# Two-batch transformer block stack: unrolled item lists in place of stage-by-stage loops

**Profile.** The page is one execution under the profiler, slowest core; times in us unless marked ns, Lnnn a source line. Parts: engine busy times, 40 slices in busy tenths (PEclk is TensorE's granted clock), DMA queues, the critical chain, the costliest instruction groups (busy, mean ns, idle before and its releaser), DMA issues. The chain is left out here.

```text
span 705.5 us, 14549 instructions
## 1 busy us (share of the span) xinstructions
PE 571.8 (81%) x4743; PEld 360.2 (51%) x4772; DVE 493.3 (70%) x1269; ACT 404.7 (57%) x859; POOL 133.9 (19%) x221
## 2 busy tenths in 40 slices
PE   1717699999999999882247889999999999999962
PEld 1403334333333433332125668777777777777751
DVE  7578987777868768246868468676767676767736
ACT  2420276776777667772114377666666666666732
POOL 9620113122131322423680000000000000000004
PEclk9967999999999999997559599999999999999985
DMA  2088355172443604000120000000000000000002
GB/s 74 0 293 249 89 124 127 43 164 47 118 92 73 165 3 96 3 1 16 23 96 1 9 1 8 7 7 6 6 7 6 6 6 6 6 6 6 1 1 60
DMA packets 26756, 36.23 MB, mean 51 GB/s; under 512 B 5220, under 2 KB 13028, under 8 KB 26724
## 3 DMA queue, kind: packets, MB, share of 16 engines
q1 hardware_dynamic: 26724, 35.82, 20.0%
HBM read 22.55 MB, written 7.34 MB: 42 GB/s over the span
## 5 line engine op out<-in xcount | busy, mean ns | idle before, releaser
L554 ACT ACTIVATE probs<-PS 128x512 f32<-128x512 f32 (+1 forms) x304 | 158.6, 579 | 83.7 <-PE PS L614 77.3
L508 DVE TENSOR_REDUCE neg<-PS 128x1 f32<-128x640 f32 (+7 forms) x176 | 172.6, 1026 | 47.8 <-PE PS L602 47.2
L599 PE MATMUL PS<-k,q 128*128 128x512 bf16 (+3 forms) x371 | 97.1, 338 | 27.4 <-DVEq L493 16.8
L482 POOL TENSOR_SCALAR_AFFINE_SELECT probs<-probs 128x128 f32<-128x128 f32 (+2 forms) x176 | 61.5, 350 | 213.0 <-ACT probs L554 207.7
L614 PE MATMUL PS<-q,k 128*128 128x512 bf16 (+3 forms) x368 | 93.4, 325 | 3.5 <-ACT probs L554 1.7
L1350 ACT ACTIVATE pr<-pr,nmin 128x160 f32<-128x160 f32 x256 | 86.5, 418 | 16.8 <-DVE nmin L1254 16.8
L632 PE MATMUL PS<-probs,vb 128*32 128x512 f32 (+3 forms) x768 | 81.8, 498 | 3.9 <-POOL probs L482 3.1
L1254 DVE CUSTOM_DVE_ANT_0 pr<-PS,mw 128x160 f32<-128x160 f32 x240 | 62.1, 320 | 14.5 <-PE PS L1407 10.1
L847 POOL TENSOR_TENSOR xs<-xs,w_bias 128x1024 f32<-128x1024 f32 x4 | 9.3, 2338 | 326.8 <-DVEq L828 326.8
L599 PEld LDWEIGHTS PS<-k,q 128*128 128x128 bf16 x384 | 33.6, 100 | 68.3 <-DVE neg L508 34.6
L614 PEld LDWEIGHTS PS<-q,k 128*128 128x128 bf16 x384 | 30.9, 97 | 58.2 <-ACT probs L554 48.9
(11 more groups left out here) (184 smaller groups left out, 845.5 us busy)
## 6 DMA issues: line engine op xcount, KB each, us to landing
q<-q_dram SPq DMA_DIRECT2D x48, 192.0 KB
k<-k_dram SPq DMA_DIRECT2D x16, 576.0 KB
k_dram<-parts SPq DMA_DIRECT2D x6, 768.0 KB, 8.5
vb<-va SPq DMA_DIRECT2D x8, 512.0 KB
q_dram<-parts SPq DMA_DIRECT2D x2, 768.0 KB, 5.8
xs<-in_L_attn_a_x_dram SPq DMA_DIRECT2D x2, 512.0 KB, 4.6
out_dram<-xs SPq DMA_DIRECT2D x4, 256.0 KB, 2.3
hw<-bhT SPq DMA_DIRECT2D x14, 64.0 KB, 1.8
```

The lines of the kernel that those rows point to most:

```text
L482: pool.affine_select(out=v, in_=v, compare_op=ALU.is_ge, fill=zero, base=0, pattern=[[0, nh], [1, P]], channel_multiplier=-1).then_inc(mas ...
L508: dve.tensor_reduce(neg[:, par, h0:h0 + nh, t], src, X, ALU.max, negate=True).then_inc(max_drained, 1)
L554: act.activation(probs[:, at % PROB_SLOTS, 0:nh * w], PS[:, 4 + at % SCORE_BANKS, 0:nh * w], ACT.Exp).then_inc(exped, 1)
L599: mm = pe.matmul(PS[:, bank, at:at + ws], q1[:, par, h, P * t:P * (t + 1)], k1[:, par, h, s0:s0 + ws], start=True, stop=not last)
```

**Old kernel.**

| what | value |
|---|---|
| median of 3 runs | 706.87 us (706.84 to 707.54) |
| the profiled execution | 707.24 us, its span 705.5 us |
| PE, DVE, ACT, POOL busy | 571.8, 493.3, 404.7, 133.9 us |
| HBM read, written | 22.55 MB, 7.34 MB |
| instructions | 14549 |

**Computes.**

```python
x = x + _L0_attn_a_ref(_layernorm(x), W, b)          # 16 heads of 8, full causal attention over 1024 rows
x = x + _L0_ffn_ref(_layernorm(x), weight_q, weight_scale, bias)     # rows quantised to int8, one 128x128 matmul
x = x + _L0_attn_b_ref(_layernorm(x), norm_w, w_q, w_k, w_v, w_out, scorer_w, scorer_b)
x = x + _L0_ffn_ref(_layernorm(x), weight_q, weight_scale, bias)

def _L0_attn_b_ref(...):                              # 16 heads of 64, windows of 128 rows, 32 picked rows
    h = x * rsqrt(mean(x * x) + EPS) * norm_w
    ll = einsum('bhnqd,bhnkd->bhnqk', qw, kw) * scale     # own window, causal
    scores = (einsum('bsd,do->bso', h, scorer_w) + scorer_b)[..., 0]
    _, idx = top_k(scores, 32)
    lg = einsum('bhsd,bhgd->bhsg', q, kg) * scale         # keys of the 32 picked rows
    attn = softmax(concatenate([ll, lg]))
    o = attn_window @ vw + attn_picked @ vg
    return x + einsum('bse,ed->bsd', o, w_out)
```

**Patch.** All loops are gone. A Python table gives each item of work a planned time, and the items are sorted into one straight list for each engine. The 8 steps of the first attention now run batch 0's four head groups first, and then batch 1's. Batch 0's middle chain (`f` items) stands between batch 1's attention steps, and batch 1's chain between batch 0's window steps. The second `ffn` is done in quarters (`g` items), each when its four tiles are done. The first attention stores and loads its parts by head groups, without the threefold copy of k in DRAM. One stack in SBUF serves both maxima and scores, where there were two, and three stacks rotate. The square roots of the middle chain and of the second `ffn` are replaced by a bit guess and three Newton steps on POOL. The products with the picked rows' values take 64 contraction rows where they took 128 with zeros, and outputs are turned back at the end of each attention step.

```diff
+STEP_A, STEP_B = 30.0, 16.5
+MAX_START, STEP_START = 40.0, 62.0
+F_STRETCH = (1.35, 1.3)
...
+F_DVE = [("st1", 0.0), ("rq1", 2.5), ("hl1", 3.0), ("sz", 7.0), ("zm", 8.5), ("cl", 10.3), ("rd", 11.2),
+         ("ac0", 17.5), ("ac1", 20.0), ("st2", 24.0), ("rq2", 26.0), ("xn", 29.5), ("hn", 31.0), ("sv0", 39.0), ("sv1", 41.5)]
+F_DVE += [(f"t{'mir'[i % 3]}{i // 3}", 43.0 + 1.3 * i) for i in range(11)]
+F_DVE += [("ix", 57.5), ("pk", 60.0), ("oh", 61.0), ("lt", 63.0), ("vm0", 69.5), ("vm1", 72.0)]
...
+def f_time(b, offset):
+    base = gather_time(GROUPS * (b + 1) - 1) + 3.5
+    if b == 1:
+        base = END_A + 3.0
+    return base + offset * F_STRETCH[b]
...
+def pe_order():
+
+    items = []
+    for q in range(STEPS_A):
+        items += [(max_time(q, k), "a", "max", (q, k)) for k in range(NM + 1)]
+        items += [(score_time(q, u), "a", "score", (q, u)) for u in range(NU)]
+        items += [(weigh_time(q, g), "a", "weigh", (q, g)) for g in range(NG)]
+        items.append((gather_time(q), "a", "gather", (q, 0)))
+    items += f_items(F_PE) + g_items(G_PE) + local_items(B_PE) + first_projections(0.0)
+    return ordered(items)
...
+def better_root(pool, chain, out, y, t, a):
+
+    chain(pool.tensor_tensor(a, y, y, ALU.mult))
+    chain(pool.tensor_tensor(a, a, t, ALU.mult))
+    chain(pool.tensor_scalar(a, a, -0.5, 1.5, ALU.mult, ALU.add))
+    return pool.tensor_tensor(out, y, a, ALU.mult)
...
-    stacks = [sb(name, [P, 2, QUAD, SEQ], BF16) for name in ("q1", "k1", "q2", "k2")]
...
+        qst = [mem.at(f"qst{i}", at_s[i], [P, QUAD, SEQ], BF16) for i in range(STACKS)]
+        kst = [mem.at(f"kst{i}", at_s[i] + 8 * K, [P, QUAD, SEQ], BF16) for i in range(STACKS)]
...
+                for side, dram in enumerate((q_dram, k_dram)):
+                    sp.dma_start(dram[i, g].rearrange("c d h t -> (d h) c t"),
+                                 parts[32 * g:32 * (g + 1), side, :, i]).then_inc(stored[i][g], 16)
...
-                for r in range(4):
-                    pe.matmul(half(r), vg[:, par, g, r], pgT[:, g], start=g % 2 == 0 and r < 2, stop=False, skip_group_check=True)
...
+                for g in range(4):
+                    for r in (0, 2, 1, 3):
+                        two = slice(HD_B * (r // 2), HD_B * (r // 2 + 1))
+                        pe.matmul(out_of(s, g, r), vg[i][two, g, r], pgT[two, g], start=g == 0, stop=False, skip_group_check=True)
...
-            with pe.Fori(1, TILES - 1) as i:
-                step(i, 0)
-                step(i, 1)
-            step(TILES - 1, 0)
-            step(TILES - 1, 1)
+            for what, name, at in PE_ORDER:
+                if what == "f":
+                    between(name, at)
+                elif what == "g":
+                    last(name, at)
```

More of the change, by code:

```diff
@@ L55, with start_a @@
 MASKED = [u for u, x in enumerate(PROB_UNITS) if DIAG[x[0]]]
[L58 to L65, removed]
+PROB_SLOTS = NU // 2
+SCORE_LAG, WEIGH_LAG, TURN_LAG = 0.04, 0.07, 0.08
+MAX_AHEAD = 3
+STEP_A, STEP_B = 30.0, 16.5
+MAX_START, STEP_START = 40.0, 62.0
+F_STRETCH = (1.35, 1.3)
+def start_a(q):
+    return STEP_START + STEP_A * q
@@ L66, in order_of_step, with start_b, probability_times @@
+END_A = start_a(STEPS_A) + 8.0
+PROLOGUE_B = 12.0
+START_B = END_A + PROLOGUE_B
+def start_b(s):
+    return START_B + STEP_B * s
+def probability_times():
+    cols = [PROB_GROUPS[g][3] * n for g, _, n in PROB_UNITS]
+    total, at, scores, done = sum(cols), 0, [], []
+    for c in cols:
+        scores.append(at / total + SCORE_LAG)
         at += c
         done.append(at / total)
-    for g in range(NG):
-        items.append((done[UNITS_OF[g][-1]] + SCORE_LAG + WEIGH_LAG, 1, "weigh", g))
+    weighs = [done[UNITS_OF[g | 1][-1]] + SCORE_LAG + WEIGH_LAG for g in range(NG)]
@@ L84 @@
[L84 to L94, removed]
+    maxima = []
+    for k in range(NM + 1):
+        x = (sum(widths[:k]) - sum(widths[:MAX_AHEAD])) / sum(widths) + (1 if k < MAX_AHEAD else 0)
+        maxima.append(x * (1 - TURN_LAG) + (TURN_LAG if k == NM or k < MAX_AHEAD else 0))
+    return scores, weighs, maxima
@@ new lines, with max_time, score_time @@
+SCORE_AT, WEIGH_AT, MAX_AT = probability_times()
+def max_time(q, k):
+    if q == 0 or (q == 1 and k < MAX_AHEAD and False):
+        widths = [P * (t + 1) * n for t, _, n in MAX_UNITS]
+        return MAX_START + (STEP_START - MAX_START - 1) * sum(widths[:k]) / sum(widths)
+    if k < MAX_AHEAD:
+        return start_a(q - 2) + STEP_A * MAX_AT[k] if q >= 2 else STEP_START - 0.5 + 0.1 * k
+    return start_a(q - 1) + STEP_A * MAX_AT[k]
+def score_time(q, u):
+    return start_a(q) + STEP_A * SCORE_AT[u]
@@ new lines, in local_items, with first_projections @@
+def local_items(table):
+    items = []
+    for s in range(-1, STEPS_B):
+        for name, offset in table:
+            at = s + AHEAD_B.get(name[0], 0)
+            if name in ("g", "out"):
+                at = s
+            if s < 0 and not name[0] in "sen":
+                continue
+            if at < STEPS_B and not (name in PROJECTIONS and at < 2):
+                items.append((start_b(s) + offset if s >= 0 else START_B - PROLOGUE_B + offset, "b", name, at))
+    return items
+def first_projections(lag):
+    return [(start_a(STEPS_A - 1) + 9.0 + 1.3 * (6 * s + n) + lag, "b", name, s) for s in range(2) for n, name in enumerate(PROJECTIONS)]
@@ new lines, in f_items, with g_items, ordered @@
+def f_items(table):
+    return [(f_time(b, offset), "f", name, b) for b in range(BATCH) for name, offset in table]
+def g_items(table):
+    return [(g_time(n, offset), "g", name, n) for n in range(QUARTERS) for name, offset in table]
+def ordered(items):
+    return [x[1:] for x in sorted(items, key=lambda x: x[0])]
+def pe_order():
+    items = []
+    for q in range(STEPS_A):
[5 more added lines that the diff above has]
+    return ordered(items)
@@ new lines, in dve_order, with act_order @@
+def dve_order():
+    items = []
+    for q in range(STEPS_A):
+        items += [(max_time(q, k) + 0.6, "a", "max", (q, k)) for k in range(NM)]
+        items.append((max_time(q, NM - 1) + 0.61, "a", "parts", (q, 0)))
+        items.append((max_time(q, NM) + 0.6, "a", "rows", (q, 0)))
+        items.append((gather_time(q) + 0.6, "a", "divide", (q, 0)))
+    return ordered(items + f_items(F_DVE) + g_items(G_DVE) + local_items(B_DVE))
+def act_order():
+    items = []
+    for q in range(STEPS_A):
+        items += [(score_time(q, u) + 0.5, "a", "exp", (q, u)) for u in range(NU)]
+        items += [(copy_time(q, c), "a", "copy", (q, c)) for c in range(2)]
+    return ordered(items + f_items(F_ACT) + g_items(G_ACT) + local_items(B_ACT) + first_projections(0.9))
@@ new lines, in pool_order @@
+def pool_order():
+    items = []
+    for q in range(STEPS_A):
+        items += [(score_time(q, u) + 1.1, "a", "mask", (q, u)) for u in MASKED]
+        items.append((gather_time(q) + 3.0, "a", "add", (q, 0)))
+    return ordered(items + f_items(F_POOL) + g_items(G_POOL))
+PE_ORDER, DVE_ORDER, ACT_ORDER, POOL_ORDER = pe_order(), dve_order(), act_order(), pool_order()
+RING = {}
+for _what, _name, _at in PE_ORDER:
+    if _what == "a" and _name in ("max", "gather"):
+        RING[_name, _at] = len(RING)
@@ new lines, with unit_before, place @@
+SCORE_BANK = {(q, u): 4 + (q * NU + u) % (3 if q < GROUPS else 2) for q in range(STEPS_A) for u in range(NU)}
+def unit_before(q, u):
+    n = q * NU + u
+    return max((m for m in range(n) if SCORE_BANK[divmod(m, NU)] == SCORE_BANK[q, u]), default=None)
+LAST_IN_BANK_6 = max(q * NU + u for (q, u), bank in SCORE_BANK.items() if bank == 6)
+SPOT = {}
+_uses = [0] * 8
+def place(key, bank):
+    SPOT[key] = (bank, _uses[bank])
+    _uses[bank] += 1
+place(("wT",), 0)
+for _n, _bank in enumerate((1, 2, 3, 4, 5, 6, 7, 0)):
+    place((("hT", 0, _n) if _n < 2 else ("qkv"[_n // 2 - 1], 0, _n % 2)), _bank)
@@ new lines @@
+for _n, _bank in enumerate((4, 5, 6, 7, 4, 5, 6, 7)):
+    place((("hT", 1, _n) if _n < 2 else ("qkv"[_n // 2 - 1], 1, _n % 2)), _bank)
+place(("wq",), 0)
+PROJECT_USES = list(_uses)
+_turn = 0
+for _what, _name, _at in PE_ORDER:
+    if _what == "f" and _at == 0:
+        place((_what, _name, _at), 6)
+    elif _what == "b" and _name in PROJECTIONS and _at < 2:
+        place((_what, _name, _at), (6 * _at + PROJECTIONS.index(_name)) % 4)
+    elif _what in "fg" or (_what == "b" and _name[0] in "pqkv"):
+        place((_what, _name, _at), 4 + _turn % 2)
+        _turn += 1
@@ L97, in make_identity, with over, per_row @@
+MISC_USES = list(_uses)
+FIRST_TURNED = min((n, key) for key, (bank, n) in SPOT.items() if bank == 4 and n >= PROJECT_USES[4])[1]
+def over(ap, shape):
+    return ap.to_broadcast(shape)
+def per_row(values, n=TILES):
+    return over(values[:, :, None], [P, n, DIM])
 def make_identity(pool, tile, made):
@@ L169, in project_a @@
[L169 to L191, removed]
-        x_in = [sem(f"x_in{i}") for i in range(BATCH)]
[L194 to L207, removed]
```

(138 more changed lines are left out.)

1874 lines of the change are left out of this document (870 added, 1004 removed).

**After the run.** Change in run time: +2.8%.

The changed kernel took 727.34 us (median of 4 runs, 724.2 to 728.43), the kernel before 706.86 us: a ratio of 1.0282, 95% interval 1.0247 to 1.0318. It is slower by about 20 us.

What follows compares the result with a forecast made beforehand. PE was taken to bound the first attention and the windows, with serial waits at start, middle and tail; 64 + 252 + 18 + 279 + 14 = 627 us, predicted as 625 us, range 598 to 655.

Steps and rivals of the forecast that it cites:

- The direction: Whole kernel: faster, 625 us predicted; chance 0.94 of being faster by over 0.2%.
- the price of the chain in the two long stretches: First attention: late maxima add 10 us, making 252; windows: batch 1's chain adds about 12 us of PE and waits.
- The forecast's rival: In-order lists: late chain items hold up attention items behind them, about 720 us; slower by over 0.2% had chance 0.05.
- PE's work in the attention stays: First attention: PE's work unchanged, so about 242 us before the added chain delay.
- The start: Before the first full step: half of batch 0's store traffic and no k copies bring it about 16 us forward, to 64.
- The hand-over: Middle: only the last gather and first window's scores and exponentials stay, about 18 us in place of 78.
- The tail: End of kernel: one quarter in place of all rows, three Newton steps on POOL, about 14 us for 23.5.
- The products with picked values: Windows: 39 us of products in the stretch; with 64 rows pairs share the array, taking 15 us off.

**Why the prediction was wrong.**

The main causes of the measured +20 us are two. First, the middle chain laid between other work was not nearly free: the stage of 85 us fell to 8 us, but the attention steps that took in batch 0's chain and the first window projections took 57.5 us more, and the window steps beside batch 1's chain 31.9 us more. Second, the matmuls of the first attention now contract over 72 and 75 rows, not 128, and TensorE fell to its lower clock (1.2 GHz) at the start and in the steps with waits: with 128 rows put back alone the kernel took 708.64 us in place of 727.34. Without the second the change still gains nothing on the 706.86 us of the kernel before; that is mostly the first's doing.

**The direction, 625 us forecast, 727 measured.** The forecast was of a faster kernel, and its range of 598 to 655 us doesn't hold the result. The step that failed first is the price of the chain in the two long stretches: 10 us for the attention and 12 us for the windows. The stretches grew by 57.5 and 31.9 us. The forecast named the mechanism in the attention, lists in order that make some maxima late, and mis-sized it: no measured time stood behind the 10 us. Each engine takes one list in order. PE runs at most two maxima ahead of VectorE, so a chain item of 1.2 to 2.2 us on VectorE delays a maximum, and PE stands still behind it.

The 57.5 us of the attention come apart as follows. The thin matmuls are 13.4 us of it (169.9 against 156.5 with 128 rows). The chain and the first window projections are 30.7 us (156.5 against 125.8 with both moved behind the attention, 128 rows in both). The last 13.4 us (125.8 against 112.4 in the kernel before) stay with neither; most of it is likely the third score bank, below. Of the 30.7 us, 21.4 fell on the three steps that hold nearly all of the chain (117.8 us against 96.4), for which the forecast had 10, and 9.3 on the fourth, with the projections (38.7 against 29.4), which it had at nothing in this stretch. PE's own work is a large part: 11.1 us of matmuls for the chain, where the forecast had "a few us", and 12.6 us of projections. VectorE's items are another, and the two overlap: taking 35 us of both chains' VectorE work out of the kernel with 128 rows, with all order and waits kept, brought it from 708.64 to 683.28 us. The attention steps became 14.6 us shorter and the window steps 13.9 us, and PE's waits for VectorE ahead of maxima in batch 1's attention fell from 10.1 to 0.8 us.

In the windows the growth is waiting: PE was idle for 32.9 us in the first seven steps, where it had been for 5.0. Of that, 15.0 us is one wait in the first step, in which VectorE was busy for 18.77 of 21.40 us, and with the thinned chain that step still took 18.4 us. What the rest of the 31.9 us divides into stays open.

The forecast's rival was that every late chain item holds up what stands behind it in each list, at 720 us. Its mechanism is a part of what was seen. That its number lies near 727 is luck: it knew nothing of the clock, and without the clock's part the kernel took 708.64 us.

**The clock was assumed, and not as a term.** The forecast said that PE's work in the attention stays, at 242 us, and so took it at the clock of 0.99 that the kernel before had. The change also drops the rows of zeros from the stacks, which the forecast put at nothing. At the upper clock that holds: an attention step took 29.9 us with 72 and 75 rows and 29.8 us with 128. But the rows matter for the clock: from 60 to 80 us the granted clock was 0.50 with 72 and 75 rows and 0.93 with 128. The kernel before with only its rows cut to 72 and 75 showed 0.50 there too, for 0.91, and took 713.6 us, a ratio to the kernel before of 1.0091 (1.006 to 1.0122). In the changed kernel the rows are worth 18.7 us by the medians and 16.9 by the spans of the profiled executions (726.5 and 709.6): 2.6 at the first exponential, 4.3 in batch 0's attention, 13.4 in batch 1's, 0.7 in the hand-over, less 4.1 us lost behind it. The Trainium skill ("TensorE: Matmul & The Clock Gate", "Part 1: The HAM clock gate") says that the clock is gated by how busy PE has been recently. The traces here show that busy time alone doesn't hold it: PE was busy for 18.31 us of 20 at 0.50, and for 11.91 of 20 at 0.93 with the full rows.

**The third score bank.** It wasn't in the forecast. The change gives one of three PSUM banks for scores to the chain in batch 1's steps. With two banks in batch 0's steps as well, these took 32.6 us for 29.9. So 2.7 us a step, about 11 us in four steps if it adds up there, against the 13.4 us that were left above. With 128 rows and with the chain and the projections behind, PE waited 11.5 us for ScalarE's exponentials in batch 1's four steps, where it waited 1.7 us in the last four of the kernel before. No run gave batch 1's steps the third bank.

**The start, 16 us sooner forecast, 4.6 us later measured.** The forecast let the halved store traffic shorten the way to the first maxima. They began at 57.5 us, before at 55.3. The rate points to a reason. The DMA view has the busy tenths and GB/s in 40 slices, first of the changed kernel from 25 to 60 us, then of the kernel before from 30 to 60 us:

```profile
DMA  0000000079999999875579687768651111221222
GB/s 0 0 0 0 0 0 0 0 178 199 213 197 239 290 215 197 229 206 103 140 197 187 103 140 131 122 150 150 112 140 47 75 75 84 84 75 75 103 85 89
```

```profile
DMA  0000000699999999994037899999999998779988
GB/s 0 0 0 0 11 0 0 246 371 371 380 374 369 382 393 371 393 382 161 0 76 254 197 246 262 227 257 325 279 358 393 401 407 336 309 309 352 399 336 325
```

In the changed kernel the DMA engines are 9 tenths busy at 197 to 290 GB/s, with stores in pieces of 192 KB by head groups; in the kernel before they are as busy at 369 to 393 GB/s, with stores of 768 KB, and a little later, among loads, at 227 and more. The changed kernel also requests three stacks at once, from 37 to 51 us. No run changed either, so the cause of these 2.2 us isn't shown. The other 2.4 us came later, with the maxima at the lower clock: with 128 rows the first exponential came 2.6 us sooner. The forecast had also counted from 80 us, where the first exponential before came at 84.4.

**Middle and end.** The hand-over was to take 18 us. It took 8.2 us to the first window exponential, but PE's wait of 15.0 us in the first window step follows. The tail gained 4.9 us, by the cuts of the table, where 9.5 had been forecast. These steps were right in kind. But the quarters of the last layer cost in the windows: in the changed kernel a window step without a chain item, and then one with a quarter beside it, are

```profile
540.30:557.50 17.20, 16.64 (x169) 13.26 (x170) 12.29 (x52) 12.27 (x30) 1.41 (x6) 1.00 0.01 2
557.50:579.20 21.70, 17.63 (x177) 13.62 (x178) 15.96 (x67) 13.20 (x30) 4.29 (x10) 1.00 0.05 14
```

4.5 us more, with 3.7 us more of VectorE work. VectorE also waits 1.3 us there for POOL's twelve small Newton instructions of 0.20 us each, which start 0.28 us apart.

**The products with picked values.** Forecast 15 us off the windows. PE's busy time in them fell from 41.8 to 18.8 us, more than that. But a window step with nothing laid beside it fell only from 17.65 us (35.3 for two) to 17.2 us, or 7 us in 16 steps. The mechanism was right; the gain that reached the span is at most about half the forecast. No run changed these products alone.

**What to carry to other kernels.**

Work laid beside other work is paid for on every engine that takes its list in order. Price it at its full time on the engine that bounds the stretch (here its own busy time grew by 23.5 us where the stretch grew by 30.7), and look at its items on the engine that feeds the bound one, even where that engine has idle time; try it with the items thinned before building the rest. Keep rows of zeros in a stack where they cost no time, or look at the granted clock after dropping them: here nothing was saved at the upper clock, and half the clock was lost in places. When several parts change at once, undo the least suspicious one too; here it was worth 18.7 us, nearly the whole difference to the kernel before.

**What the runs showed of the hardware.**

- The granted clock depended on how many rows a matmul contracts over. Same program, 72 and 75 rows for 128: 0.50 for 0.91 between 60 and 80 us. In steps in which PE hardly waits, thin matmuls ran at the upper clock (1.00 from 121.9 to 211.5 us of the changed kernel, with PE busy for 87.3 of 89.6 us).
- With 128 rows waits of PE in the same steps did less harm: 0.98 over batch 1's attention, with PE idle for 24.1 us of it, for 0.84 with 72 and 75 rows and 18.5 us idle. In the windows of the changed kernel, with PE busy for only 14.16 us from 480 to 500 us, the clock stayed at 1.00.
- DMA engines 9 tenths busy moved 197 to 290 GB/s in one mix of stores and loads and 369 to 393 in another.
- In the windows 512 matmuls over 64 rows, by turns in the two row halves, have PE busy for 18.8 us, against 41.8 us for as many over all 128 rows.
